# Weights transposed and packed by the host in place of transposes on TensorE

## The diff under test

The host transposes the weights and packs them into three tensors: w_att (128 x 512), w_ffn (128 x 6912) and w_route (128 x 8). Three DMAs bring them straight to wT and rT. The transposes of weights, the copies of them out of PSUM, and the buffers nat and rt_nat are gone. VectorE scales the q block of wT in place, and TensorE's first matmul of a chunk waits for that. SyncE waits for the loads of w_ffn and w_route at the end of the preparation.

```diff
--- before.py
+++ after.py
@@ -42,13 +42,13 @@
 BISECT = 36
 
 
-def prepare(nc, T, x, wq, wk, wv, wo, bo, thr, up, gate, down, router, up_s, gate_s, down_s, c_in, wmod, qk_aug):
+def prepare(nc, T, x, w_att, w_ffn, w_route, bo, thr, c_in, wmod, qk_aug):
 
     sem = T.sem
     loads = sem("prep_loads"); att_loads = sem("prep_att_loads"); cload = sem("prep_c_load"); consts = sem("prep_consts")
     chain_p = sem("prep_chain_pool")
     silu_done = sem("prep_silu"); mod_ready = sem("prep_mod_ready"); mod_done = sem("prep_mod_done")
-    wt_ready = sem("prep_wt_ready"); wt_even = sem("prep_wt_even"); wt_odd = sem("prep_wt_odd")
+    q_scaled = sem("prep_q_scaled")
     chain = sem("prep_chain_dve"); chain_a = sem("prep_chain_act")
     x_loaded = [sem(f"prep_x_loaded{n}") for n in range(2)]
     var_ready = sem("prep_var"); std_ready = sem("prep_std"); xhat_ready = sem("prep_xhat")
@@ -57,8 +57,6 @@
     qkv_used = sem("prep_qkv_used"); parts_ready = sem("prep_parts")
     tp_ready = sem("prep_tp_ready"); tp_done = sem("prep_tp_done"); qtok_done = sem("prep_qtok_done")
     stored = [sem(f"prep_stored{w}") for w in range(2)]
-    nat = T.nat
-    groups = (NWT + 3) // 4
     NCH = B * S // CHUNK
 
     with nc.Block() as block:
@@ -70,17 +68,10 @@
             sp.dma_start(T.borow[:, :], bo.rearrange("(a n) -> a n", a=1)).then_inc(cload, 16)
             sp.dma_start(T.thr0[:, :], thr.partition_broadcast(P)).then_inc(cload, 16)
             sp.dma_start(T.x[:, 0:CT, :], x[0:CHUNK, :].rearrange("(t p) c -> p t c", p=P)).then_inc(x_loaded[0], 16)
-            for n, w in enumerate((wq, wk, wv, wo)):
-                sp.dma_start(nat[:, n, :], w).then_inc(att_loads, 16)
+            sp.dma_start(T.wT[:, 0:4 * C], w_att).then_inc(att_loads, 16)
             sp.dma_start(T.x[:, CT:, :], x[CHUNK:, :].rearrange("(t p) c -> p t c", p=P)).then_inc(x_loaded[1], 16)
-            n = 4
-            for w, ws in ((gate, gate_s), (up, up_s)):
-                sp.dma_start(nat[:, n:n + E * FB, :], w.rearrange("e (f p) c -> p (e f) c", p=P)).then_inc(loads, 16)
-                sp.dma_start(nat[:, n + E * FB:n + (E + 1) * FB, :], ws.rearrange("(f p) c -> p f c", p=P)).then_inc(loads, 16)
-                n += (E + 1) * FB
-            sp.dma_start(nat[:, n:n + E * FB, :].rearrange("p (e f) n -> p e (f n)", e=E), down.rearrange("e c h -> c e h")).then_inc(loads, 16)
-            sp.dma_start(nat[:, n + E * FB:n + (E + 1) * FB, :].rearrange("p f n -> p (f n)"), down_s).then_inc(loads, 16)
-            sp.dma_start(T.rt_nat[:, :], router).then_inc(loads, 16)
+            sp.dma_start(T.wT[:, 4 * C:], w_ffn).then_inc(loads, 16)
+            sp.dma_start(T.rT[:, :], w_route).then_inc(loads, 16)
 
             for ch in range(NCH):
                 for w in range(2):
@@ -92,6 +83,7 @@
                                      T.qkT[:, w * PARTS + part, :].unsqueeze(1).broadcast_to([P, PARTS, CHUNK])).then_inc(stored[w], 16)
             for w in range(2):
                 sp.wait_ge(stored[w], NCH * PARTS * 16)
+            sp.wait_ge(loads, 2 * 16)
 
         @block.gpsimd
         def _(pool):
@@ -175,11 +167,6 @@
                                    T.pA[:, (g % 2) * 512 + 2 * C:(g % 2) * 512 + 3 * C].rearrange("p (h d) -> p h d", d=D),
                                    ACT.Copy).then_inc(v_done, 1)
                 copy_parts(ch)
-
-            for k in range(1, groups, 2):
-                m = min(4, NWT - 4 * k)
-                act.wait_ge(wt_ready, k + 1)
-                act.activation(T.wT[:, 4 * k * C:(4 * k + m) * C], T.pM[:, 0:m * C], ACT.Copy).then_inc(wt_odd, 1)
 
         @block.vector
         def _(dve):
@@ -231,9 +218,8 @@
                 last = dve.tensor_tensor(g, g, size, ALU.mult)
             link(last)
 
-            dve.wait_ge(wt_ready, 1)
-            dve.tensor_scalar(T.wT[:, 0:C], T.pO[:, 0:C], float(D) ** -0.5, None, ALU.mult)
-            dve.tensor_copy(T.wT[:, C:4 * C], T.pO[:, C:4 * C]).then_inc(wt_even, 1)
+            dve.wait_ge(att_loads, 16)
+            dve.tensor_scalar(T.wT[:, 0:C], T.wT[:, 0:C], float(D) ** -0.5, None, ALU.mult).then_inc(q_scaled, 1)
 
             def normalise(ch):
                 for t in range(CT):
@@ -269,13 +255,6 @@
                     link(dve.tensor_copy(qkp[:, 1, :], T.rem[:, :]))
                     done(dve.tensor_tensor(qkp[:, 2, :], T.rem[:, :], qkp[:, 1, :], ALU.subtract), parts_ready, g + 1)
 
-            for k in range(2, groups, 2):
-                m = min(4, NWT - 4 * k)
-                dve.wait_ge(wt_ready, k + 1)
-                dve.tensor_copy(T.wT[:, 4 * k * C:(4 * k + m) * C], T.pO[:, 0:m * C]).then_inc(wt_even, 1)
-            dve.wait_ge(wt_ready, groups + 1)
-            dve.tensor_copy(T.rT[:, :], T.pA[:, 0:E]).then_inc(wt_even, 1)
-
         @block.tensor
         def _(pe):
             pe.wait_ge(cload, 80)
@@ -289,12 +268,6 @@
             pe.wait_ge(mod_done, 1)
             pe.wait_ge(consts, 1)
 
-            def weights(k):
-                dst = T.pM if k % 2 else T.pO
-                for j in range(min(4, NWT - 4 * k)):
-                    last = nc.tensor.transpose(dst[:, j * C:(j + 1) * C], nat[:, 4 * k + j, :], T.ident[:, :])
-                last.then_inc(wt_ready, 1)
-
             def transpose_xhat(ch):
                 pe.wait_ge(xhat_ready, ch + 1)
                 if ch:
@@ -314,10 +287,8 @@
                             last = nc.tensor.transpose(T.pUW_b[:, o:o + P], T.qkp[:, ch % 2, t, p, w * C:(w + 1) * C], T.ident_b[:, :])
                     last.then_inc(tp_ready, 1)
 
-            pe.wait_ge(att_loads, 4 * 16)
-            weights(0)
-            pe.wait_ge(wt_even, 1)
             transpose_xhat(0)
+            pe.wait_ge(q_scaled, 1)
             for ch in range(NCH):
                 pe.wait_ge(ht_ready, ch + 1)
                 for t in range(CT):
@@ -329,13 +300,6 @@
                 if ch + 1 < NCH:
                     transpose_xhat(ch + 1)
                 transpose_parts(ch)
-
-            pe.wait_ge(loads, 7 * 16)
-            for k in range(1, groups):
-                if k >= 3:
-                    pe.wait_ge(*((wt_odd, (k - 1) // 2) if k % 2 else (wt_even, k // 2)))
-                weights(k)
-            nc.tensor.transpose(T.pA[:, 0:E], T.rt_nat[:, :], T.ident[0:E, 0:E]).then_inc(wt_ready, 1)
 
 
 def attention(nc, T, qk_aug):
@@ -1337,7 +1301,6 @@
     def sb(name, shape, dt):
         return ctx.enter_context(nc.sbuf_tensor(name, shape, dt))
 
-    T.nat = sb("nat", [P, NWT, C], F32)
     T.cT = sb("cT", [P, B], F32)
     T.sc = sb("sc", [P, B], F32)
     T.wmod = sb("wmod", [P, 6 * C], F32)
@@ -1351,7 +1314,6 @@
     T.xhatx = sb("xhatx", [P, B * QT, C], F32)
     T.rem = sb("rem", [P, 2 * C], F32)
     T.qkT = sb("qkT", [P, 2 * PARTS, CHUNK], BF16)
-    T.rt_nat = sb("rt_nat", [E, C], F32)
 
 
 def place_attention(T, nc, ctx):
@@ -1433,13 +1395,12 @@
     T.ohT = sb("ohT", [E, CHUNK], BF16)
 
 
-def build(nc, x, wq, wk, wv, wo, bo, thr, up, gate, down, router, up_s, gate_s, down_s, c_in, wmod, out, qk_aug):
+def build(nc, x, w_att, w_ffn, w_route, bo, thr, c_in, wmod, out, qk_aug):
     with ExitStack() as kept:
         T = Places(nc, kept)
         with ExitStack() as ctx:
             place_prepare(T, nc, ctx)
-            prepare(nc, T, x.rearrange("b s c -> (b s) c"), wq, wk, wv, wo, bo, thr, up, gate, down, router,
-                    up_s, gate_s, down_s, c_in, wmod, qk_aug)
+            prepare(nc, T, x.rearrange("b s c -> (b s) c"), w_att, w_ffn, w_route, bo, thr, c_in, wmod, qk_aug)
         with ExitStack() as ctx:
             place_attention(T, nc, ctx)
             attention(nc, T, qk_aug)
@@ -1454,11 +1415,29 @@
     from concourse.bass_utils import run_bass_kernel_spmd
 
     nc = bacc.Bacc("TRN2", target_bir_lowering=False, num_devices=1)
-    names = ["attn_x", "attn_Wq", "attn_Wk", "attn_Wv", "attn_Wo", "attn_bo", "attn_adaptive_threshold", "ffn_up", "ffn_gate",
-             "ffn_down", "ffn_router", "ffn_w_up_s", "ffn_w_gate_s", "ffn_w_down_s", "c", "wmod"]
+
+    def given(name):
+        return np.asarray(inputs["L0_" + name])
+
+    def hidden_first(routed, shared):
+        both = np.concatenate([given(routed), given(shared)[None]], axis=0)
+        return both.transpose(2, 0, 1).reshape(C, (E + 1) * F)
+
+    down = np.concatenate([given("ffn_down"), given("ffn_w_down_s")[None]], axis=0)
+    laid = {
+        "x": given("attn_x"),
+        "w_att": np.concatenate([given("attn_W" + n).T for n in "qkvo"], axis=1),
+        "w_ffn": np.concatenate([hidden_first("ffn_gate", "ffn_w_gate_s"), hidden_first("ffn_up", "ffn_w_up_s"),
+                                 down.reshape(E + 1, C, FB, P).transpose(3, 0, 2, 1).reshape(P, (E + 1) * FB * C)], axis=1),
+        "w_route": given("ffn_router").T,
+        "bo": given("attn_bo"),
+        "thr": given("attn_adaptive_threshold"),
+        "c": given("c"),
+        "wmod": given("wmod"),
+    }
     arrays, args = {}, []
```

(4 more changed lines are left out.)

## What the kernel has to compute

```python
mod = (_silu(L0_c) @ L0_wmod).reshape(B, 6, 1, -1)
sa, ca, ga, sb, cb, gb = (mod[:, n] for n in range(6))          # ga, gb kept at least 0.25 from zero
h = _layernorm(x) * (1 + ca) + sa
x = x + ga * attention(h)
h = _layernorm(x) * (1 + cb) + sb
return x + gb * feed_forward(h)

def attention(x):                       # B, S, C = 2, 1024, 128; 16 heads of 8
    q, k, v = (heads(x @ W.T) for W in (Wq, Wk, Wv))
    scores = einsum('bhqd,bhkd->bhqk', q, k) / sqrt(8)
    kth = top_k(scores, 512)[0][..., -1:]
    keep = (scores >= kth) & (scores >= clip(adaptive_threshold, 0, 1))
    attn = softmax(where(keep, scores, -inf))
    return merge(einsum('bhqk,bhkd->bhqd', attn, v)) @ Wo.T + bo

def feed_forward(x):                    # 8 experts of hidden 256, and a shared one
    onehot = one_hot(argmax(x @ router.T), 8)
    u, g = einsum('bc,ehc->ebh', x, up), einsum('bc,ehc->ebh', x, gate)
    ye = einsum('ebh,ech->ebc', silu(g) * u, down)
    ys = silu(x @ w_gate_s.T) * (x @ w_up_s.T) @ w_down_s.T
    return einsum('ebc,be->bc', ye, onehot) + ys
```

## Where the time went without the edit

| | before |
|---|---|
| time, median of 3 (lowest to highest) | 1333.52 us (1327.5 to 1336.46) |
| span of the profiled execution | 1328.3 us |
| PE busy in the span | 1008.1 us (76%), 4667 matmuls |
| DVE busy | 853.4 us (64%) |
| ACT busy | 752.0 us (57%) |
| POOL busy | 273.2 us (21%) |
| granted TensorE clock, tenths, 40 slices of 33.2 us | 9865579697878787787969787878968868999999 |
| preparation | 0 to 75.4 us |
| attention | 75.4 to about 1060 us |
| feed-forward | from there to the end |

### Profiler output for the unedited kernel

One profiled execution on the slowest core, in us unless ns is written; L12 is line 12 of the kernel. 1 busy time (PEld: TensorE's weight loads), 2 busy tenths in 40 slices (PEclk: granted clock), 3 DMA queues, 4 the chain that ended last, 5 costly groups with the idle time before them and its releaser, 6 DMA issues. The chain is left out here.

```text
span 1328.3 us, 17779 instructions
## 1 busy us (share of the span) xinstructions
PE 1008.1 (76%) x4667; PEld 368.7 (28%) x4667; DVE 853.4 (64%) x1412; ACT 752.0 (57%) x1128; POOL 273.2 (21%) x1156
## 2 busy tenths in 40 slices
PE   3675678676767767685767676777887859999998
PEld 2421222122222222121222222222222224444443
DVE  5566678686868677586868686867865633434524
ACT  1567678584958576675858495857856422121210
POOL 3303232231313131322213131313222000000000
PEclk9865579697878787787969787878968868999999
DMA  4620101101010101010010101010110000000000
GB/s 159 236 94 27 40 31 32 36 20 37 27 38 18 38 19 45 28 28 28 27 37 23 32 27 38 18 43 19 31 33 14 11 0 1 0 8 8 1 8 8
DMA packets 35139, 45.52 MB, mean 34 GB/s; under 512 B 4553, under 2 KB 20050, under 8 KB 35026
## 3 DMA queue, kind: packets, MB, share of 16 engines
q1 hardware_dynamic: 35026, 44.45, 11.1%
HBM read 33.56 MB, written 10.49 MB: 33 GB/s over the span
## 5 line engine op out<-in xcount | busy, mean ns | idle before, releaser
L608 ACT ACTIVATE E<-ps 128x1024 f32<-128x1024 f32 x256 | 261.5, 1021 | 248.0 <-PE ps L920 246.8
L776 DVE SCALAR_TENSOR_TENSOR E<-ps,E 128x1024 f32<-128x1024 f32 x256 | 312.4, 1220 | 57.5 <-PE ps L933 51.4
L767 DVE TENSOR_SCALAR_CACHE_REDUCE Sc<-ps 128x1024 f32<-128x1024 f32 x256 | 311.4, 1220 | 38.3 <-PE ps L908 28.2
L908 PE MATMUL ps<-KA,QA 72*128 72x512 bf16 x512 | 195.0, 472 | 166.3 <-DVE Sc L767 117.8
L614 ACT ACTIVATE junk_a<-Sc,negthr 128x1024 bf16<-128x1024 f32 x256 | 292.8, 1145 | 19.4 <-DVE Sc L767 11.5
L920 PE MATMUL ps<-QB,KB 102*128 102x512 bf16 x512 | 183.6, 445 | 55.6 <-ACT E L608 53.4
L933 PE MATMUL ps<-QB,KB 99*128 99x512 bf16 x512 | 179.6, 437 | 12.3 <-DVE E L776 11.0
L803 PE MATMUL ps<-E,V 128*32 128x512 f32 x1024 | 176.0, 767 | 3.2 <-DVE E L776 3.2
L1240 PE MATMUL ps<-xe,wT 128*128 128x512 f32 x256 | 122.6, 624 | 0.1
L908 PEld LDWEIGHTS ps<-KA,QA 72*128 72x128 bf16 x512 | 34.6, 106 | 281.3 <-DVE Sc L767 170.5
L632 ACT ACTIVATE junk_a<-Ss,tc 128x1024 bf16<-128x1024 f32 x80 | 92.3, 1154 | 32.4 <-POOL tc L533 32.3
(11 more groups left out here) (218 smaller groups left out, 1027.5 us busy)
## 6 DMA issues: line engine op xcount, KB each, us to landing
qk_aug<-qkT SPq DMA_DIRECT2D x24, 384.0 KB, 4.0
QA<-qk_aug SPq DMA_DIRECT2D x32, 144.0 KB
KA<-qk_aug SPq DMA_DIRECT2D x32, 144.0 KB
KS<-qk_aug SPq DMA_DIRECT2D x32, 144.0 KB
QS<-qk_aug SPq DMA_DIRECT2D x32, 144.0 KB
QB<-qk_aug SPq DMA_DIRECT2D x32, 144.0 KB
KB<-qk_aug SPq DMA_DIRECT2D x32, 144.0 KB
nat<-in_ffn_down SPq DMA_DIRECT2D x1, 1024.0 KB
```

The costliest lines, as they stand in the source:

```text
L608: act.activation(T.E[:, (n + 1) % 4, :], T.pW[:, :], ACT.Exp).then_inc(e_ready, 1)
L767: dve.tensor_scalar(T.Sc[:, n % 4, :], a_bank(i, n), 1.0, None, ALU.mult, ALU.max, accum_out=T.M[:, n:n + 1]).then_inc(a_copied, 1)
L776: dve.scalar_tensor_tensor(T.E[:, n % 4, :], u_bank(i, n), 0.0, T.E[:, n % 4, :], ALU.is_ge, ALU.mult).then_inc(p_ready, 1)
L908: last = nc.tensor.matmul(a_bank(i, n)[:, c * 512:(c + 1) * 512], T.QA[0:KROWS, ea, ta * P:(ta + 1) * P], T.KA[0:KROWS, ea, c * 512:(c + 1 ...
```

## Timing with the edit

Change in run time: -3.3%.

| | before | after |
|---|---|---|
| time, median (lowest to highest) | 1331.18 us (1327.5 to 1336.46) | 1285.88 us (1284.45 to 1287.65) |
| ratio, 95% interval | | 0.967 [0.964, 0.970] |
| span of the profiled execution | 1328.3 us | 1282.9 us |
| attention's first load issued | 75.41 us | 69.62 us |
| first matmul of attention | 80.12 us | 74.11 us |

The kernel is 3.3% faster, 45 us. The forecast was 1328.5 us, 0.4%, and its range ended at 1319. Every ratio in this document leaves out an execution that lies more than 1.5% above its kernel's fastest; there is one such, of 1307.07 us.

The account below looks back on a forecast made before the run. The prediction took only the preparation to change, bounded at its end by the landing of the q and k stores. 3.7 + 0.8 + 0.5 = 5 us took 1333.5 to 1328.5 us, range 1319 to 1338.

Parts of the forecast that it names:

- attention and feed-forward keep every instruction, with the same operands: After the preparation: the change acts only in the preparation, so the forecast counted no gain in attention or feed-forward.
- The preparation, forecast at 5 us: Preparation before attention: 3.7 us at its end, 0.8 at its head and 0.5 from the dropped weight copy.
- the wait for x: Head of the preparation: VectorE waits 4.1 us for x's second part; fewer weight loads ahead save 0.8 us.
- Scaling q in place of scaling it and copying k, v and o: Preparation: the copy of k, v and o weights (0.55 us) goes, the scaling of q stays; 0.5 us.
- That tail: End of the preparation: it ends when the q and k stores land, about 71.4 us, not 75.1; 3.7 us.
- The rival of a lower clock: Preparation's chunks: idle TensorE gets clock 0.5, 16 matmuls double, +10 us, near 1339 us; slower by over 1%: 0.04.
- a clock "between 0.5 and 0.8": Attention: the granted clock wanders in that span, so a shift alone may move a few microseconds either way.

## Afterwards

### Why the prediction was wrong

- **The main cause is not in the preparation.** The forecast gave 5 us to the preparation and nothing to attention; the kernel gained 45 us, most of it in attention. VectorE's program got nine instructions shorter ahead of attention. That moved the start of its loop in attention away from a boundary between two blocks of instructions, and the idle time at each jump back to the loop's start fell from about 9.6 to 6.2 us. The 11 turns from the loop's first operation to that of its last turn took 36.8 us less, of the 45.4 us between the two profiles; 6.0 came in the preparation and 2.5 between it and the loop, of which 1.8 are idle time at the loop's entry. Shown from both sides: the new kernel with nine do-nothing instructions put back on VectorE took 1328.5 us, and the old kernel, with all its transposes, took 1293.7 us with a single such instruction added, against 1331.5 us without.
- **The step that failed** was "attention and feed-forward keep every instruction, with the same operands", taken to mean that they keep their time. They kept the instructions, not the places of them. The row that would have warned was on the page: 120.7 us of VectorE's idle time ahead of the copy of M to Mp, which is the first operation of every turn, put down to "issue", 15 times. That is 8 us each time for something that no engine and no DMA of the profile explains, at the point where the engine's program jumps, and the largest wait of VectorE in the whole kernel. The prediction did not ask what it was. Asking would not have given the sign, since the place of the boundary wasn't known, but it would have been a reason for a wider range. The runs showed in place of "nothing" a gain of 36.8 us in attention, without a change to its instructions. None was slower than the old place, so what a range should have allowed on that side they don't say.
- **The preparation, forecast at 5 us, gave 6.0 us in the profile** up to attention's first matmul (80.12 to 74.11 us). At the head the wait for x fell by 2.2 us (4.14 to 1.98) and x was there 1.8 us earlier, where 0.8 was counted: the DMA engines moved up to 455 GB/s there, against 381 at most before, so they were not as full as I took them. Scaling q in place of scaling it and copying k, v and o gave 0.4 us where 0.5 was counted. At the end attention's first load follows 3.8 us behind the issue of the last store (65.87 to 69.62 us); before it was 7.1 us, behind the transposes. That tail gave 3.3 us where 3.7 was forecast.
- **In the total those 6 us are not resolved.** The old kernel's preparation is not the same length each time. Attention's first matmul started at 80.1 us in it, but at 77.2 and 77.3 us with one and with four do-nothing instructions added. In these two profiles VectorE went on with the second part of x 0.9 to 1.0 us earlier, and the granted clock from 62 to 76 us, in the final transposes, was 0.95 and 0.98 in place of 0.75. In four profiles of the new kernel, as it is and with nine, ten and twenty such instructions on VectorE, that matmul started at 73.0 to 75.0 us. Between the means of the three and of the four lie 4.1 us. With VectorE's loop at the same bad place, new and old kernel took 1328.5 and 1331.5 us, ratio 0.997 [0.994, 1.000]. That is what the forecast was about, and 3 us fit it; but the interval reaches no change. The mechanism forecast for the preparation was right, but the total lay outside the range for a reason that the forecast did not have.
- **The rival of a lower clock did not come.** It supposed 0.5 in the chunks. The granted clock was 1.00 from 20 to 40 us and 0.78 from 40 to 60, against 0.91 and 0.83 before. For attention the forecast expected a few microseconds either way from a clock "between 0.5 and 0.8"; the profile's slices reach 0.9 there. The clock does move the time: in the old kernel with four do-nothing instructions, one turn at 0.65 took 64.8 us and one at 0.82 took 58.1 us. But it doesn't make the 36.8 us. The old kernel's turns at a granted clock of 0.81 took 60.5 to 61.5 us, while three turns of the new kernel with twenty do-nothing instructions added took 58.0 to 58.3 us at 0.79. From 252 to 870 us the clock was 0.80 in the old kernel, 0.83 in the new, 0.78 in the new with nine instructions put back and 0.83 with ten. Whether it follows the pauses was not tested.
- **What the other engines' programs have to do with it** is settled by the old kernel: with one instruction more on VectorE and every other engine's program unchanged it took 1293.7 us. From the other side, the new kernel with 7 instructions put back on ScalarE, 8 on SyncE and 59 on TensorE, VectorE untouched, took 1289.3 us. That puts back all that ScalarE's built program lost, but not all of SyncE's (10) and TensorE's (118).
- **That a block of instructions is being fetched** is read from the packets. In the gap ahead of the turn's first operation the instruction queue moved 4 packets in the old kernel and 3 in the new. The old kernel's fourth started 6.9 to 8.1 us into the gap, and the operation came behind it, at 9.0 to 9.9; in the new kernel the operation came at 6.1 to 6.6 us, ahead of the fourth. Over the whole span the kernels whose loop starts behind the boundary fetched 83 or 84 packets where those whose loop starts ahead of it fetched 95, at 84 one fewer for each of the 11 jumps back. The Trainium skill, "Runtime: NRT & Kernel Launch", section "Instruction fetch mechanics", says that engines take their instructions in blocks by DMA, in order, and that a taken branch to a target outside the blocks held stalls until the block has been fetched. The traces agree: the fallback that VectorE jumps over is about 530 instructions long in the program, and VectorE idles at both jumps of a turn (3.0 and 6.9 us in the old kernel, 3.1 and 3.5 us in the new). The same section of the Trainium skill gives blocks of 16 KiB; the packets of this queue are of 8.2 KB (0.78 MB in 95), and since one instruction's shift saved one such packet a turn, not two, they look like units of their own. A second instruction queue moved 18 packets of 16 KB. Which engine a packet belongs to no trace says; that these are VectorE's is read from their times, which repeat with its turns. Only one boundary was located.

### What to carry to other kernels

Where an engine loops, and above all where it also jumps over a long branch, its time can depend on where its code lies: moving VectorE's code by one instruction was worth 38 us here. Before a gain or a loss of a few per cent is put down to a change ahead of such a loop, look for the idle time "issue" at the loop's first instruction in both profiles, and time the kernel with some do-nothing instructions added to that engine. Count instructions in the built program: by the source the change took ten from VectorE, by the built program nine (3414, then 3405), and one was all that it took. Look at the granted clock of each turn too, before two sums over a loop are compared.

### What the runs showed of the hardware

- A jump back to the start of VectorE's loop in attention cost it 3.5 us (from the semaphore that it raises ahead of the jump to the turn's first operation) with its first instructions in one block, and 6.9 us with the boundary behind the first of them. The jump ahead of it, over some 530 instructions of a fallback search, with the reading of a flag, took 3.0 us more either way. The last two iterations stand behind the loop and are reached without the jump back: 3.1 and 2.8 us of idle in the old kernel, 3.1 twice in the new. The second iteration, ahead of the loop, idles 4.3 us in both.
- With the boundary behind the loop's tenth instruction (the new kernel) the second block comes late too, but most of that hides behind the two operations of 1.22 us each that run meanwhile: none to 0.6 us of idle are left ahead of the operation that needs it, a copy to rowsT.
- Semaphore increments at a point where the engine idles cost nothing that shows: with twenty of them on VectorE the new kernel took 1283.3 us (one time), without any 1285.9.
